# Self-attention row maxima of a head group in two halves of four query tiles

### What is the reference?

```python
q, k, v = (einsum('bsd,hde->bhse', x, W) for W in (Wq1, Wk1, Wv1))   # v has a bias too
scores = einsum('bhse,bhte->bhst', q, k) * HEAD ** -0.5
scores = where(tril(ones(1024, 1024)), scores, -inf)
p = softmax(scores, axis=-1)          # the kernel subtracts the exact row maximum
o = einsum('bhst,bhte->bhse', p, v)
```

### What was edited?

The eight query tiles of a group are split in two halves, tiles 0 to 3 and 4 to 7. The maxima go half by half, and each half is turned, split and stored by itself, with a semaphore of its own; units of the first half of queries (the first 16) wait for the first half's rows, those of the second half for the second's. For group 0, the 16 maxima of the first half and 8 of the second are placed among the last projections; the other 8 go in units 0 to 6 of its own scores. For later groups the maxima run from unit 7 of the group before to unit 6 of their own. The query pack is laid out with the half as an outer index, so each half is loaded by four DMAs of its own (eight per pack where there were four). The steps that hung on the one "neg" of group 0 (column sums for the gates on PE, two memsets and a power on POOL) hang on the turn of its second half. `negm` moves to a buffer of its own and is zeroed once.

```diff
-ROW_ORDER = [0, 7, 6, 1, 2, 5, 4, 3]
-NEG_AT, PV_LAG, OUT_AT, STEP_WEIGHT, ROW_WEIGHT = 40, 3, 3, 600, 100
+ROW_ORDERS = [0, 3, 1, 2], [7, 4, 6, 5]
+NEG_AT, PV_LAG, OUT_AT, STEP_WEIGHT, ROW_WEIGHT, EARLY_MAXIMA = 7, 3, 3, 600, 100, 8
...
+def half_order(m, half):
+    return [("max", m, j, st) for j in range(GRP) for st in ROW_ORDERS[half]]
 def maxima_places():
     places = {}
     units = len(STEPS) * GRP
     steps_work = [STEP_WEIGHT + 512 * (c + 1) - max(P * tt, 512 * c) for tt, c in STEPS for _ in range(GRP)]
-    for m in range(GROUPS):
-        maxima = [(j, st) for j in range(GRP) for st in ROW_ORDER]
-        if m == 0:
-            for k, at in enumerate(maxima):
-                places.setdefault((0, k // 2), []).append(("max", 0) + at)
-            continue
-        window = [(m - 1, u) for u in range(NEG_AT - 1, units)] + [(m, u) for u in range(NEG_AT - 1)]
-        work = [ROW_WEIGHT + P * (st + 1) for _, st in maxima]
+    for u in range(NEG_AT):
+        rest = half_order(0, 1)[EARLY_MAXIMA:]
+        places[(0, u)] = rest[len(rest) * u // NEG_AT:len(rest) * (u + 1) // NEG_AT]
+    for m in range(1, GROUPS):
+        maxima = half_order(m, 0) + half_order(m, 1)
+        window = [(m - 1, u) for u in range(NEG_AT, units)] + [(m, u) for u in range(NEG_AT)]
+        work = [ROW_WEIGHT + P * (st + 1) for _, _, _, st in maxima]
         done, passed = 0, 0
         total = sum(steps_work[u] for _, u in window)
         for n, u in window:
             passed += steps_work[u]
             while done < len(maxima) and sum(work[:done + 1]) * total <= passed * sum(work):
-                places.setdefault((n, u), []).append(("max", m) + maxima[done])
+                places.setdefault((n, u), []).append(maxima[done])
                 done += 1
+                if done == len(maxima) // 2:
+                    places[(n, u)].append(("neg", m, 0))
...
 def attention_plan():
     places = maxima_places()
-    for n in range(GROUPS + 1):
-        units = len(STEPS) * GRP
-        for u in range(units):
-            if n > 0:
-                tt, c = STEPS[u // GRP]
-                yield "score", n - 1, tt, c, u % GRP
-            if u == 1 and n > 1:
-                yield "evach", n - 2, 1
-            if u == OUT_AT and n > 1:
-                yield "outh", n - 2, 1
-            if u == EVAC_AT and n > 0:
-                yield "evach", n - 1, 0
-            if u == HALF_OUT_AT and n > 0:
-                yield "outh", n - 1, 0
-            if n == 1 and CONTEXT_AT <= u < CONTEXT_AT + 10:
+    early = half_order(0, 0)
+    for k in range(3):
+        yield from early[4 * k:4 * k + 4]
+        yield "project", 0, EARLY_STEPS + k
+    yield from early[12:]
+    yield "project", 0, EARLY_STEPS + 3
+    yield "neg", 0, 0
+    late = half_order(0, 1)[:EARLY_MAXIMA]
+    for k in range(4):
+        yield from late[EARLY_MAXIMA * k // 4:EARLY_MAXIMA * (k + 1) // 4]
+        yield "project", 0, EARLY_STEPS + 4 + k
+    for n in range(GROUPS):
+        for u in range(len(STEPS) * GRP):
+            if u == NEG_AT:
+                yield "neg", n, 1
+            tt, c = STEPS[u // GRP]
+            yield "score", n, tt, c, u % GRP
+            if u == 1 and n > 0:
+                yield "evach", n - 1, 1
+            if u == OUT_AT and n > 0:
+                yield "outh", n - 1, 1
+            if u == EVAC_AT:
+                yield "evach", n, 0
+            if u == HALF_OUT_AT:
+                yield "outh", n, 0
...
-            if n == 0 and u < PROJ_STEPS - EARLY_STEPS:
-                yield from places.get((n, u), [])
-                yield "project", n, EARLY_STEPS + u
-            elif u != NEG_AT:
-                yield from places.get((n, u), [])
-            if u == NEG_AT and n < GROUPS:
-                yield "neg", n
-                yield from places.get((n, u), [])
-            if n > 0 and u % GRP == PV_LAG and u > GRP:
-                yield ("pv", n - 1) + STEPS[u // GRP - 1]
-        if n > 0:
-            yield ("pv", n - 1) + STEPS[-1]
+            yield from places.get((n, u), [])
+            if u % GRP == PV_LAG and u > GRP:
+                yield ("pv", n) + STEPS[u // GRP - 1]
+        yield ("pv", n) + STEPS[-1]
...
-        PACKQ = [region(2048 * s, 2048).bitcast(BF16).rearrange("p (j s) -> p j s", j=GRP)
+        PACKQ = [region(2048 * s, 2048).bitcast(BF16).rearrange("p (c j s) -> p c j s", c=2, j=GRP)
...
-                        pe.wait_ge(pack_in[slot], (QUERY_LOADS + KEY_LOADS) * 16 * (n // SLOTS + 1))
+                        pe.wait_ge(pack_in[slot], (2 * QUERY_LOADS + KEY_LOADS) * 16 * (n // SLOTS + 1))
...
                 elif op == "neg":
-                    first = wide(1)
-                    claim(("neg", n), [first])
-                    drained(pe, ("max", n, GRP - 1, ROW_ORDER[-1]))
-                    filled(nc.tensor.transpose(PS[0:GRP * TPB, first, 0:P], negm[:, n % 2, :], ident[:, :]), ("neg", n))
-                    if n == 0:
+                    first, half = wide(1), at[0]
+                    claim(("neg", n, half), [first])
+                    drained(pe, ("max", n, GRP - 1, ROW_ORDERS[half][-1]))
+                    filled(nc.tensor.transpose(PS[0:32 * half + 16, first, 0:P], negm[:, n % 2, 0:32 * half + 16], ident[:, :]),
+                           ("neg", n, half))
+                    if (n, half) == (0, 1):
                         gate_columns()
                 elif op == "score":
                     tt, c, j = at
                         if n == 0:
                             claim(("idle", 1), [4], 0, 0)
                             busy(12, 4)
-                        pe.wait_ge(mrows_in[slot], 3 * 16 * (n // SLOTS + 1))
+                    if tt == FIRST_OF[c] and j == 0:
+                        pe.wait_ge(mrows_in[c][slot], 3 * 16 * (n // SLOTS + 1))
                     lo = max(P * tt, 512 * c)
                     w = 512 * c + 512 - lo
                     bank = (4, 5, 7)[ring % 3]
                     claim(("score", n, tt, c, j), [bank])
                     ins = mm(PS[:, bank, 0:w], PACKK[slot][0:ROWS + 3, j, P * tt:P * tt + P],
-                             PACKQ[slot][0:ROWS + 3, j, lo:lo + w])
+                             PACKQ[slot][0:ROWS + 3, c, j, lo - 512 * c:512])
...
-                    load_query_rows(PACKQ[n % SLOTS], parts, GRP, pack_in[n % SLOTS])
+                    for half in range(2):
+                        load_query_rows(PACKQ[n % SLOTS][:, half], parts[:, :, 512 * half:512 * half + 512], GRP, pack_in[n % SLOTS])
...
-                sp.wait_ge(mparts_ready, n + 1)
-                for r in range(3):
-                    sp.dma_start(PACKQ[n % SLOTS][ROWS + r:ROWS + r + 1, :, :].rearrange("o j (t s) -> o (j t) s", s=P),
-                                 mparts[:, n % 2, r, :]).then_inc(mrows_in[n % SLOTS], 16)
+                for half in range(2):
+                    sp.wait_ge(mparts_ready, 2 * n + half + 1)
+                    for r in range(3):
+                        sp.dma_start(PACKQ[n % SLOTS][ROWS + r:ROWS + r + 1, half, :, :].rearrange("o j (t s) -> o (j t) s", s=P),
...
-                    ins = v.tensor_reduce(negm[:, n % 2, TPB * j + st:TPB * j + st + 1],
+                    at_column = 32 * (st // 4) + 4 * j + st % 4
+                    ins = v.tensor_reduce(negm[:, n % 2, at_column:at_column + 1],
...
-                    key = ("neg", n)
+                    half = at[0]
+                    key = ("neg", n, half)
                     arrived(dve, key)
-                    src = PS[0:GRP * TPB, uses[key][0], 0:P]
+                    rows = slice(32 * half, 32 * half + 16)
+                    src, part, rest = PS[rows, uses[key][0], 0:P], mparts[rows, n % 2], mrest[rows]
                     if n >= 2:
 
-                        dve.wait_ge(mrows_in[(n - 2) % SLOTS], 3 * 16 * ((n - 2) // SLOTS + 1))
-                    link(v.tensor_copy(mparts[:, n % 2, 0, :], src))
-                    ins = v.tensor_tensor(mrest, src, mparts[:, n % 2, 0, :], ALU.subtract)
-                    released(ins, key)
+                        dve.wait_ge(mrows_in[half][(n - 2) % SLOTS], 3 * 16 * ((n - 2) // SLOTS + 1))
+                    link(v.tensor_copy(part[:, 0, :], src))
+                    released(v.tensor_tensor(rest, src, part[:, 0, :], ALU.subtract), key)
                     drained(dve, key)
-                    link(v.tensor_copy(mparts[:, n % 2, 1, :], mrest))
-                    v.tensor_tensor(mparts[:, n % 2, 2, :], mrest, mparts[:, n % 2, 1, :],
-                                    ALU.subtract).then_inc(mparts_ready, 1)
-                    if n == 0:
+                    link(v.tensor_copy(part[:, 1, :], rest))
+                    v.tensor_tensor(part[:, 2, :], rest, part[:, 1, :], ALU.subtract).then_inc(mparts_ready, 1)
+                    if (n, half) == (0, 1):
                         arrived(dve, "simsum")
```

(55 more changed lines are left out.)

### Where does the old version spend its time?

The page is one execution under the profiler, slowest core; times in us unless marked ns, Lnnn a source line. Parts: engine busy times, 40 slices in busy tenths (PEclk is TensorE's granted clock), DMA queues, the critical chain, the costliest instruction groups (busy, mean ns, idle before and its releaser), DMA issues.

```text
span 610.0 us, 7994 instructions; the slowest of 8 cores (597.3 to 610.0 us)
## 1 busy us (share of the span) xinstructions
PE 486.9 (80%) x2723; PEld 292.5 (48%) x2724; DVE 350.9 (58%) x782; ACT 233.9 (38%) x518; POOL 179.9 (29%) x269
## 2 busy tenths in 40 slices
PE   5717889989998855859979595387798898697698
PEld 2303534344342214234559493253334787585598
DVE  1315977777773557246274657362633598875355
ACT  2412005657666740514652614024355113102162
POOL 1840113232323315130381702280022015507110
PEclk9777959999998985865779789786955998999979
DMA  8782970080200044650000000917002500002000
GB/s 213 205 144 62 212 101 1 2 175 10 38 4 3 0 97 59 170 69 22 0 1 1 2 1 26 312 25 159 3 2 88 189 1 1 0 1 69 1 0 18
DMA packets 30214, 37.91 MB, mean 62 GB/s; under 512 B 10314, under 2 KB 24544, under 8 KB 29536
## 3 DMA queue, kind: packets, MB, share of 16 engines
q1 hardware_dynamic: 29888, 34.28, 25.4%
q0 software_dynamic: 288, 3.15, 1.4%
HBM read 30.33 MB, written 6.79 MB: 61 GB/s over the span
## 4 chain that ended last, share of the span: by engine, by line
PE 58%; DVE 20%; DMA 7%; issue 6%; ACT 5%; SPq 2%; POOL 1%; DVEq 0%; ACTq 0%
PE PS L883 53%; DVE ARENA L2146 3%; DMA ARENA<-xq_parts 2%; DMA X<-in_x 2%; ACT ARENA L1672 2%; DVE ARENA L2376 2%; DVE stats L1893 2%; DMA ARENA<-qk_parts 1%; PE PS L1068 1%; DVE H L1903 1%; DVE H L1911 1%; DVE H L1920 1%; SPq L867 1%; PE PS L1198 1%; DVE ARENA L2209 1%
## 5 line engine op out<-in xcount | busy, mean ns | idle before, releaser
L883 PE MATMUL PS<-ARENA 128*17 128x512 f32 (+12 forms) x840 | 145.6, 455 | 26.0 <-DMA ARENA<-qk_parts 15.3
L2146 DVE TENSOR_REDUCE ARENA<-PS 128x1 f32<-128x128 f32 (+7 forms) x128 | 90.2, 750 | 35.2 <-PE PS L883 34.4
L1672 ACT ACTIVATE ARENA<-PS 128x512 f32<-128x512 f32 (+3 forms) x192 | 82.2, 497 | 68.5 <-PE PS L883 67.7
L883 PEld LDWEIGHTS PS<-ARENA 128*17 128x17 f32 (+4 forms) x840 | 41.3, 100 | 99.8 <-issue 40.8
L2464 POOL TENSOR_TENSOR rstd<-var,halves 128x4 f32<-128x4 f32 (+1 forms) x17 | 18.2, 1070 | 176.9 <-DVE var L1898 100.1
L2491 POOL TENSOR_SCALAR_AFFINE_SELECT ARENA<-ARENA 128x128 f32<-128x128 f32 x128 | 36.6, 296 | 93.9 <-ACT ARENA L1672 91.6
L883 PE MATMUL PS<-ARENA,W 77*17 77x512 f32 (+2 forms) x152 | 47.7, 644 | 10.2 <-DMA ARENA<-W 6.9
L883 PE MATMUL PS<-WQKVP,TRR 128*128 128x512 f32 x144 | 48.0, 416 | 4.8 <-DVE ARENA L2376 4.8
L1583 ACT ACTIVATE H<-X,lean,rstd 128x256 f32<-128x256 f32 x32 | 16.7, 590 | 60.1 <-DVE lean L1888 60.1
L883 PE MATMUL PS<-W,ARENA 96*128 96x77 bf16 x256 | 22.0, 243 | 17.2 <-DMA ARENA<-xq_parts 12.7
L883 PEld LDWEIGHTS PS<-WQKVP,TRR 128*128 128x128 f32 x144 | 28.1, 199 | 11.6 <-DVE ARENA L2376 5.9
(11 more groups left out here) (275 smaller groups left out, 883.9 us busy)
## 6 DMA issues: line engine op xcount, KB each, us to landing
ARENA<-qk_parts SPq DMA_DIRECT2D x36, 128.0 KB, 7.4
ARENA<-in_w SPq DMA_DIRECT2D x2, 2048.0 KB, 11.4
ARENA<-in_wqkv POOLq DMA_DIRECT2D x2, 1536.0 KB, 11.2
ARENA<-in_wf SPq DMA_DIRECT2D x2, 1024.0 KB, 8.0
BC<-in_bcast SPq DMA_DIRECT2D x1, 1920.0 KB, 16.7
qk_parts<-ARENA SPq DMA_DIRECT2D x4, 384.0 KB, 6.1
ARENA<-qk_parts SPq DMA_DIRECT2D x4, 384.0 KB, 5.8
qk_parts<-ARENA SPq DMA_DIRECT2D x2, 768.0 KB, 3.9
```

The costliest lines, as they stand in the source:

```text
L883: return nc.tensor.matmul(o, lhsT, rhs, start=start, stop=stop, **kw)
L1672: ins = nc.scalar.activation(PROB[GRP * (step % 2) + j][:, 0:w], PS[:, uses[key][0], 0:w], ACT.Exp, scale=HD ** -0.5)
L2146: ins = v.tensor_reduce(negm[:, n % 2, TPB * j + st:TPB * j + st + 1], PS[:, bank:bank + 2, :].rearrange("p b s -> p (b s)")[:, 0:P * (st ...
```

### How fast was the old version?

| | before |
|---|---|
| time, median of 3 runs | 612.4 us (611.34 to 615.17) |
| profiled execution | 611.76 us, span 610.0 us on its slowest core |
| spans of the eight cores | 597.3 to 610.0 us |
| PE (TensorE matmul) busy | 486.9 us, 80% |
| DVE (VectorE) busy | 350.9 us, 58% |
| ACT (ScalarE) busy | 233.9 us, 38% |
| POOL (GpSimd) busy | 179.9 us, 29% |
| chain that ended last | PE 58%, DVE 20%, DMA 7%, issue 6%, ACT 5% |
| row maxima, L2146 on DVE | x128, 90.2 us busy |
| exponentials, L1672 on ACT | x192, 82.2 us busy |

### What was expected?

PE was taken to set the self-attention's pace. The terms -4.5 + 2 + 2.5 + 2 + 2 + 1 gave about +5 us, partly hidden in ACT's pace of the last group: +3, so 615.5 us, range 606 to 623.

### Faster or slower?

The kernel now needs 3.1% more time.

| | before | changed |
|---|---|---|
| time, median of 4 runs | 613.8 us (611.3 to 616.5) | 632.3 us (630.8 to 632.9) |
| ratio to before, 95% interval | | 1.031 (1.025 to 1.037) |
| profiled execution | 611.76 us | 630.81 us, span 628.8 us |
| first exponential, mean of 8 cores | 89.3 us | 81.2 us |
| last exponential of self-attention, mean of 8 cores | 214.9 us | 235.1 us |

The time is in the self-attention alone: its first exponential comes 8 us sooner, the stretch from first to last exponential grows from 125.6 to 153.8 us (+28), and what follows is the same. The range of the changed kernel leaves out one execution (654.9 us) and the experiment e6 two of four (629.1 and 629.8 us), in which the cores of one die ran longer than the others. Each ratio is to the kernel before as timed beside that experiment.

A forecast was written before the change was run, and what follows sets the result against it.

The forecast's parts named there:

- the likeliest case: Whole kernel: 615.5 us, about 3 us slower, within 1% of the kernel before; chance 0.54.
- The step that failed: Self-attention scores: some 14 maxima moved beside them cost 0.15 us each, 2 us; eight wide ones in group 0 another 2.
- The start: Before group 0's scores: first rows land behind the packs at 88 to 89 us, first score 4 to 5 us sooner.
- The eight wide maxima: Group 0's first seven units, 0.7 us each: DVE needs about 8 us for these maxima, costing 2 us.
- The other two terms: Group 0's start: column sums, diagonal clearing and power behind memsets, 2 to 3 us; PE's first units at slow clock, 1.
- The rival of the forecast: Group 0: waits add up without hiding, second half's rows also arrive after unit 16, 622 us; over 1% slower, chance 0.28.
- The later groups: Scores: some 14 maxima moved beside them, 0.15 us each, 2 us; four more turns, about 0.5 us each, 2 us.
- What was to hide: Last group, at ACT's pace: part of the sum of about +5 us hides there, leaving +3.

The follow-up runs named there:

- e6: The changed kernel with all 16 maxima of group 0's second half among the last projections, not 8 of them; 618.4 and 619.7 us.

### Why was the prediction wrong?

The change was forecast as no clear difference, at 615.5 us with 623 as the upper bound; it measured 632.3 us against 613.8. The sign of the likeliest case (slightly slower) held, the size did not. The step that failed is the price of the row maxima placed beside the scores, above all of the wide ones in the first units of each group. Eight wide maxima in group 0 were given 2 us and measured some 10 us. Fourteen maxima moved beside the scores and four more turns were given 4 us, while the stretches behind group 0's first 18 units grew by 16.1 us.

**The main cause.** Wide row maxima (tiles 4 to 7, 640 to 1024 columns) were put into the first seven score units of each group, eight in group 0 and four in each later group. VectorE needs 1.02 us for one of them on average, and the plan is the same on all engines, so TensorE waits for VectorE again and again, and at the turn behind the last of them. In the changed kernel 11.9 us passed between the first exponential and the turn of group 0's second half, at half clock (0.50). With all 32 maxima of group 0 made among the projections, and nothing else changed, it was 2.4 us at clock 1.00; the first 18 units took 14.1 us in place of 24.3 (mean of the eight cores; before: 12.1), and the kernel took 618.4 and 619.7 us in place of 632.3. That edit also fills TensorE's 6.9 us wait for the first rows, but filling this wait with dummy matmuls alone left the time at 632.0 us and the first 18 units at 22.7. With the maxima of the later groups also back in their old window, still in two halves, the three borders between groups (unit 1 to unit 18 of a group) and the three second parts took 99.2 us together in place of 109.4 (changed kernel: 111.5, before: 95.4), and the kernel took 616.6 us.

**Most of it is waiting, not the clock.** With the wait ahead of the first score filled by dummy matmuls, one core had a granted clock of 0.95 from the first exponential to the turn and still needed 10.1 us, as did five others, VectorE being busy 8.5 of them. So the wide maxima cost 7.7 us there with the clock nearly full, and the half clock of the changed kernel added 1.8 us. The clock falls because TensorE is starved, and it makes the loss larger, but it is the smaller part.

The Trainium skill, page "TensorE: Matmul & The Clock Gate", section "HAM oscillation — how this bites in real kernels", tells of a kernel that waits for data between short runs of matmuls, falls to the slow clock in each wait and starts each run cold. The traces here show such a cold start on core 0 of the changed kernel: TensorE sat idle 6.9 us ahead of its first score and began the scores at 0.50. Later waits there were of about 2 us at most, with 0.89, 1.00 and 0.88 at the three borders and 1.00 in the longer stretches between; on five other cores one of these longer stretches was at 0.93.

**The start: too pessimistic.** The step said that the first rows, issued behind the packs, would land at 88 to 89 us and the first score would come 4 to 5 us sooner. The order was right, the time was not. The packs were in by about 80 us on all eight cores, the first score came at 82.0 us on the slowest core and the first exponential 8.1 us sooner on the mean of the eight (89.3 to 81.2 us). Two things were missed: the forecast took its landing time from the slowest core, whose packs were the last of all eight, and the DMA engines moved more, 197 in place of 166 GB/s between 66 and 74 us. The Trainium skill, page "DMA: Bandwidth & Descriptors", section "Queues, rings and completion order", has each DMA engine take its descriptors in the order of the ring; by this, rows behind packs land late, and the trace agrees: a median of 4.6 us to landing there, 1.9 us over all such stores.

**The eight wide maxima: right place, wrong size.** The step gave 2 us to the eight maxima that VectorE cannot finish in seven units, 2 to 3 us to the column sums and the power behind the second turn, and 1 us to the clock. Together they measured 12.2 us (24.3 less 12.1). The step set VectorE's 8 us against seven units of 0.7 us, the average over a group, and then took 2 us where even that leaves 3. But the first seven units, with no maxima in them, take 2.4 us. With the maxima they can be no faster than VectorE, busy 8.5 us with these and the small work beside them, and the turn waits for the last. The maxima cost 8.6 us with the wait ahead filled both times (22.7 against 14.1), 10.2 us without (24.3 against 14.1). The other two terms were about right: filling the wait gave 1.6 us back for the clock's 1, and with the maxima gone, column sums and power kept, the stretch is 2.0 us longer than before. The rival of the forecast, 622 us by these waits adding up and the second half's rows coming late, had the first part right; the traces of cores 0 and 3 show no wait for those rows.

**The later groups: maxima and turns together, far too cheap.** The step gave 0.15 us, an average over a group, to each of 14 maxima moved beside the scores (the eight above among them), and 0.5 us to each of four more turns: 4 us in all. Borders and second parts together grew by 16.1 us (111.5 less 95.4, mean of the eight cores). In the kernel before, with its three turns moved right behind their last maximum, the self-attention grew by 2.5 us, 0.8 us each, so a turn alone is not far from the step's price. In the changed kernel, moving the turns three units away from the last maximum took 5.6 us off the borders and gave 2.8 us back in the second parts (629.4 us in all); filling the waits at the turns with dummy matmuls took off 1.9 and 1.2 us (631.2 us in all). The old window, which moves the wide maxima out of the first units and the second turns two units away from them, took off 10.2 us (109.4 less 99.2, both with group 0's maxima among the projections). So the turns are a part of it, some 3 us, and where the wide maxima stand is the larger part by difference; it was not tried alone.

**What was to hide did not.** The prediction let a part of the sum hide in the last group, which ScalarE paces. But the last border, which held no maxima before and now holds four wide ones, went from 9.3 to 14.6 us (mean of the eight cores), the largest excess of the three.

**What stays open.** With all maxima in their old windows but in halves, the kernel is still 0.8% (0.5 to 1.2%) slower than before, though its first exponential is 6.4 us sooner. Its first 18 units take 18.5 us, with VectorE busy 15.9 of them, 6.4 us more than before; its borders and second parts take 3.8 us more. What splitting itself costs in turns, stores and loads was not tried apart from the places of the maxima, nor were the wide maxima moved in the later groups with the turns left where they were.

### What carries over to other kernels?

In a plan that all engines follow in one order, count each engine's work in the very units where it is to run, not over the whole window and not at the average unit's length: 8 maxima of 1.02 us in 7 units that take 2.4 us without them are a wall, although VectorE is 57% busy on average. Price the wait for the busy engine first (7.7 us here) and add the fall of the clock to it (1.8 us here); filling an idle stretch does not help while the stretch behind it is starved. And before pulling a start forward, ask what the engines do while they wait for the new first transfer: the best place for the eight maxima was the idle time that the change itself had opened.

### What did the runs show of the hardware that was not expected?

- Filling the wait ahead of the first score of the changed kernel did not keep the clock up for long. On core 0, after 9.2 us of dummy matmuls at 1.00 (42 of them) and 1.0 us of waiting, the clock was 0.50 from 84 us on, five microseconds into the scores. On core 5, where the first score followed the dummies directly, it stayed at 0.97 or more until 90 us, while TensorE was busy 5.9 of the 9 us from 81 us on, and was 0.50 in the 6 us after that.
- Waits of 1 to 2 us at a turn dropped the clock at some borders of the changed kernel (0.89, then 1.00, then 0.88 on one core) but not at the first border of the kernel before with its turns moved, which stayed at 1.00. The same border of the same program differed from core to core: 0.89 on one, 1.00 on another.
- The same bytes of packs went in faster when the query pack was loaded in halves, with 64 and 192 KB transfers in place of 128 and 384 KB: 197 against 166 GB/s, the mean over eight cores from 66 to 74 us, while single cores over 4 us ranged from 142 to 198 GB/s before and from 157 to 256 after. Whether the halves are the reason was not tried.
